# Three norms in one gathered step per tile, and a fourth PSUM bank for VectorE

**Trace summary.** How to read it: one execution, slowest core, us unless ns; L and a number is a source line. 1 busy time by engine, 2 the same in 40 slices (tenths; PEclk the granted TensorE clock), 3 DMA queues, 4 the chain that set the end, 5 groups by cost and what they waited for, 6 DMA issues and landing times. The chain is left out here.

```text
span 2041.0 us, 35234 instructions
## 1 busy us (share of the span) xinstructions
PE 1981.2 (97%) x8576; PEld 1558.3 (76%) x8576; DVE 1779.1 (87%) x6001; ACT 1562.2 (77%) x5388; POOL 1721.6 (84%) x1441
## 2 busy tenths in 40 slices
PE   3999999999999999999999999999999999999997
PEld 2777777777777777777777777777777777777776
DVE  4988988889888889888898888898888998888998
ACT  3777777777777777777777777787777777777776
POOL 1989888898888888888888888888888988888876
PEclk9999999999999999999999999999999999999999
DMA  7100111101111101111011111011110111110100
GB/s 192 37 20 23 39 40 40 37 5 39 39 40 37 24 19 40 39 40 37 5 38 39 40 37 28 15 40 39 40 37 10 33 39 40 38 33 10 40 2 2
DMA packets 52288, 71.13 MB, mean 35 GB/s; under 512 B 16353, under 2 KB 22098, under 8 KB 52082
## 3 DMA queue, kind: packets, MB, share of 16 engines
q1 hardware_dynamic: 52082, 68.89, 14.2%
HBM read 67.30 MB, written 1.57 MB: 34 GB/s over the span
## 5 line engine op out<-in xcount | busy, mean ns | idle before, releaser
L332 ACT ACTIVATE products<-inner,xrow 128x128 f32<-128x128 f32 x4992 | 1422.9, 375 | 411.0 <-PE inner L609 389.0
L488 DVE SCALAR_TENSOR_TENSOR part<-inner,xrow,part 128x128 f32<-128x128 f32 x4608 | 1302.0, 339 | 177.5 <-PE inner L609 167.0
L607 PE MATMUL inner<-wh,ph 128*128 128x512 f32 (+1 forms) x2560 | 1099.4, 429 | 21.3 <-DVE part L488 15.4
L245 POOL TENSOR_TENSOR wide<-wide,products 128x512 f32<-128x512 f32 (+1 forms) x768 | 947.4, 1250 | 112.6 <-ACT products L332 104.9
L608 PE MATMUL inner<-wl,ph 128*128 128x512 f32 (+1 forms) x2560 | 989.8, 387 | 0.0
L609 PE MATMUL inner<-wh,pl 128*128 128x512 f32 (+1 forms) x2560 | 989.0, 386 | 0.0
L607 PEld LDWEIGHTS inner<-wh,ph 128*128 128x128 f32 x2560 | 481.4, 188 | 173.9 <-DVE part L488 72.3
L608 PEld LDWEIGHTS inner<-wl,ph 128*128 128x128 f32 x2560 | 482.4, 188 | 127.5 <-issue 52.2
L609 PEld LDWEIGHTS inner<-wh,pl 128*128 128x128 f32 x2560 | 480.8, 188 | 93.5
L245 POOL TENSOR_TENSOR wide<-products 128x512 f32<-128x512 f32 x256 | 328.3, 1299 | 146.5 <-ACT products L332 144.2
L232 POOL TENSOR_TENSOR x<-x,xa 117x512 f32<-117x512 f32 (+1 forms) x220 | 282.8, 1305 | 41.2 <-DMA x<-x 41.2
(11 more groups left out here) (33 smaller groups left out, 531.8 us busy)
## 6 DMA issues: line engine op xcount, KB each, us to landing
x<-x SPq DMA_DIRECT2D x64, 546.0 KB
x<-x SPq DMA_DIRECT2D x32, 468.0 KB
xa<-x SPq DMA_DIRECT2D x32, 234.0 KB
ws<-w SPq DMA_DIRECT2D x8, 512.0 KB, 15.1
xrow<-xr SPq DMA_DIRECT2D x32, 78.0 KB, 1.8
out<-outb SPq DMA_DIRECT2D x96, 16.0 KB, 1.4
ws<-w SPq DMA_DIRECT2D x2, 448.0 KB, 14.7
w0s<-w0a SPq DMA_DIRECT2D x1, 351.0 KB
```

Source lines behind the costliest of these rows:

```text
L245: nc.gpsimd.tensor_tensor(sum_, before, products[:, (pair * GROUPS + g) % PRODUCT_SLOTS, cols], ALU.add).then_inc(adds, 1)
L332: ins = nc.scalar.activation(products[:, num % PRODUCT_SLOTS, cols], inner[POOL][num % ACT_SLOTS][:, cols], ACT.Copy, scale=xrow[i % 2][:, ...
L488: ins = nc.vector.scalar_tensor_tensor(to, source, scalar, sum_, ALU.mult, ALU.add)
L607: nc.tensor.matmul(to, ph[k][:, rows], high, start=True, stop=False)
```

**Old kernel.**

| | before |
|---|---|
| time, median of 3 runs | 2043.25 us (2042.4 to 2043.42) |
| the profiled execution: time, span | 2042.84 us, 2041.0 us |
| TensorE matmul busy | 1981.2 us, 97% |
| VectorE busy | 1779.1 us, 87% |
| ScalarE busy | 1562.2 us, 77% |
| GpSimd busy | 1721.6 us, 84% |
| granted TensorE clock, mean | 0.996 |

**Task.**

```python
def _cin_forward(x, ws, bs):          # x: 1024 x 39 x 16, three layers of 128 units
    b, m, D = x.shape
    prev = x
    logit = []
    for k in range(len(ws)):
        h = prev.shape[1]
        z = jnp.einsum('bmd,bhd->bdmh', x, prev).reshape(b, D, m * h)
        t = jnp.einsum('bdc,co->bdo', z, ws[k]) + bs[k]
        t = jnp.transpose(t, (0, 2, 1))
        norm = jnp.sqrt(jnp.sum(t * t, axis=(-2, -1), keepdims=True))
        t = t / norm
        logit.append(t)
        prev = t
    return jnp.sum(jnp.concatenate(logit, axis=1), axis=-1)
```

**Change tried.** The squared sums of layer 2 of tile i-1, layer 0 of tile i+1 and layer 1 of tile i go into one buffer of three parts. One product with ones, one square root and one run of four VectorE operations then treat all three. The sums and roots lie in `acc12`, in the columns that the layers don't hold at that time, so the bank `norms` is gone and VectorE's groups rotate over four banks. For this the turns of layer 2 (v = 2 and 3) are moved to step 7 of the next tile, and most other places in the order are moved as well. The totals get two buffers, and the outputs of layers 1 and 2 are written in one operation.

```diff
-DVE_SLOTS, ACT_SLOTS = 3, 2
+DVE_SLOTS, ACT_SLOTS = 4, 2
...
-TURN_AT = 5
-LAYER0_AT = [4, 6, 8, 16, 17, 21, 24]
-FEATURES_AT = {2: 10, 0: 28, 1: 32}
-SQUARE2_AT, LAYER1_AT, SQUARE0_AT, SQUARE1_AT, HIGH0_AT = 7, {15: 0, 26: 1}, 25, 28, 32
-ROOT_AT = {2: 11, 0: 29, 1: 33}
+TURN1_AT, TURN2_AT = {15: 0, 25: 1}, 7
+LAYER0_AT = [5, 7, 9, 12, 17, 18, 21]
+FEATURES_AT, ROOT_AT = 31, 32
+SQUARE2_AT, LAYER1_AT, SQUARE0_AT, SQUARE1_AT, HIGH0_AT = 10, {15: 0, 26: 1}, 23, 27, 35
-Z0_AT = {0: (0, 1, 2), 10: (3, 4), 15: (5,), 18: (6,)}
-OUTPUT_AT = {2: 14, 1: 38}
+Z0_AT = {0: (0, 1, 2), 5: (3,), 10: (4, 5), 15: (6,)}
+OUTPUT_AT = 38
-SCALE_AT = 20
+SCALE_AT = 33
-SUM_AT = {2: 30, 0: 106, 1: 115}
-CHAIN_AT = {2: 44, 0: 117, 1: 134}
-COLUMNS_AT = {2: 35, 0: 139, 1: 111}
-DIVIDE_AT, LOW0_AT = 121, 138
+SUM_AT = {2: 46, 0: 94, 1: 108}
+COLUMNS_AT = {2: 54, 0: 143, 1: 114}
+CHAIN_AT = 122
+DIVIDE_AT, LOW0_AT = 128, 141
...
-        total = [sb(f"total{e}", [128, UNITS]) for e in (DVE, POOL)]
+        total = [sb(f"total{e}", [128, 2, UNITS]) for e in (DVE, POOL)]
...
-        ssq = sb("ssq", [128, TB])
-        usum = [None, sb("usum1", [128, TB]), sb("usum2", [128, TB])]
-        rroot = sb("rroot", [128, TB])
-        half = sb("half", [128, TB])
-        refined = sb("refined", [128, TB])
-        rinv = [sb(f"rinv{k}", [128, TB]) for k in range(3)]
+        ssq = sb("ssq", [128, 3, TB])
+        usum = sb("usum", [128, 3, TB])
+        rroot = sb("rroot", [128, 3, TB])
+        half = sb("half", [128, 3, TB])
+        refined = sb("refined", [128, 3, TB])
+        rinv = sb("rinv", [128, 3, TB])
-        norms = bank("norms", (128, 2 * TB))
-        nrm, root = norms[:, 0:TB], norms[:, TB:2 * TB]
+        nrm = acc12[:, 0:3 * TB].rearrange("p (k b) -> p k b", k=3)
+        root = acc12[:, 3 * TB:6 * TB].rearrange("p (k b) -> p k b", k=3)
...
-        def norm_no(layer, i):
-
-            if layer == 0:
-                return 0 if i == 0 else i * 3 - 2
-            return i * 3 + layer + 1 - (i == TILES - 1)
-
-        def out12_no(layer, i):
-
-            return 2 * i + layer
+        def norms_of(e):
+
+
+            i = e - 1
+            return [k for k, j in ((0, i + 1), (1, i), (2, i - 1)) if 0 <= j < TILES]
+
+        def square_no(layer, i):
+
+            if layer == 0 and i == 0:
+                return 0
+            e = i + (1, 1, 2)[layer] - (layer == 0)
+            before = sum(len(norms_of(n)) for n in range(e))
+            order = [k for k in (2, 0, 1) if k in norms_of(e)]
+            return before + order.index(layer)
+
+        def span(e):
+            ks = norms_of(e)
+            return slice(ks[0], ks[-1] + 1)
...
-                nc.scalar.activation(root, nrm, ACT.Sqrt, scale=0.25).then_inc(root_ready, 1)
+                nc.scalar.activation(root[:, span(e), :], nrm[:, span(e), :], ACT.Sqrt, scale=0.25
+                                     ).then_inc(root_ready, 1)
...
                     if i > 0:
                         if n == SQUARE2_AT:
                             square2(i - 1)
-                        if n == ROOT_AT[2]:
-                            square_root(norm_no(2, i - 1))
                     if i + 1 < TILES:
                         if n == SQUARE0_AT:
                             square0(i + 1)
-                        if n == ROOT_AT[0]:
-                            square_root(norm_no(0, i + 1))
                         if n == HIGH0_AT:
                             high0(i + 1)
                     if n == SQUARE1_AT:
                         square1(i)
-                    if n == ROOT_AT[1]:
-                        square_root(norm_no(1, i))
+                    if n == ROOT_AT:
+                        square_root(i + 1)
                     if i == 0 and n in ROUND2_AT:
                         round_weights(1, ROUND2_AT.index(n))
                     multiply(i, n)
             square2(TILES - 1)
-            square_root(norm_no(2, TILES - 1))
+            square_root(TILES + 1)
 
         @block.vector
         def _(dve):
...
                 return ap.rearrange("p (b d) -> p b d", d=COLS)
 
             def over_columns(t):
-                return t[:].unsqueeze(2).to_broadcast([128, TB, COLS])
+                return t.unsqueeze(2).to_broadcast([128, TB, COLS])
 
             def scale(i):
                 dve.wait_ge(turned, (i + 1) * PAIRS)
-                wait(dve, ssq_ready, norm_no(2, i))
-                nc.vector.tensor_tensor(by_columns(sq[:]), by_columns(acc12[:]), over_columns(rinv[1]), ALU.mult
+                wait(dve, ssq_ready, square_no(2, i))
+                nc.vector.tensor_tensor(by_columns(sq[:]), by_columns(acc12[:]), over_columns(rinv[:, 1, :]), ALU.mult
                                         ).then_inc(scaled_ready, 1)
 
-            def square_sum(e):
-                dve.wait_ge(sq_ready, e + 1)
-                wait(dve, nrm_ready, e)
-                nc.vector.tensor_reduce(ssq[:], by_columns(sq[:]), AX.X, ALU.add).then_inc(ssq_ready, 1)
-
-            def norm_step(n, layer, i):
-
-                e = norm_no(layer, i)
+            def square_sum(layer, i):
+                dve.wait_ge(sq_ready, square_no(layer, i) + 1)
+                wait(dve, nrm_ready, (i, i + 1, i + 2)[layer])
+                nc.vector.tensor_reduce(ssq[:, layer, :], by_columns(sq[:]), AX.X, ALU.add).then_inc(ssq_ready, 1)
+
+            def norm_step(n, e):
+
+                ks = span(e)
                 if n == 0:
                     dve.wait_ge(root_ready, e + 1)
-                    ins = nc.vector.reciprocal(rroot[:], root)
+                    ins = nc.vector.reciprocal(rroot[:, ks, :], root[:, ks, :])
                 elif n == 1:
                     dve.wait_ge(chain, e * CHAIN + 1)
-                    ins = nc.vector.scalar_tensor_tensor(half[:], nrm, 0.25, rroot[:], ALU.mult, ALU.mult)
+                    ins = nc.vector.scalar_tensor_tensor(half[:, ks, :], nrm[:, ks, :], 0.25, rroot[:, ks, :],
+                                                         ALU.mult, ALU.mult)
                 elif n == 2:
                     dve.wait_ge(chain, e * CHAIN + 2)
-                    ins = nc.vector.tensor_tensor(refined[:], root, half[:], ALU.add)
+                    ins = nc.vector.tensor_tensor(refined[:, ks, :], root[:, ks, :], half[:, ks, :], ALU.add)
                 else:
                     dve.wait_ge(chain, e * CHAIN + 3)
-                    if layer > 0:
-                        wait(dve, out12_ready, out12_no(layer, i - 1))
-                    ins = nc.vector.reciprocal(rinv[layer][:], refined[:])
+                    wait(dve, out12_ready, e - 1)
+                    ins = nc.vector.reciprocal(rinv[:, ks, :], refined[:, ks, :])
                 ins.then_inc(chain, 1)
 
             def divide(i):
-                dve.wait_ge(chain, (norm_no(0, i) + 1) * CHAIN)
+                dve.wait_ge(chain, (i + 1) * CHAIN)
                 nc.vector.scalar_tensor_tensor(by_columns(acc0[:]), by_columns(acc0[:]), bias[:, 0:1],
-                                               over_columns(rinv[0]), ALU.add, ALU.mult).then_inc(prev0_ready, 1)
+                                               over_columns(rinv[:, 0, :]), ALU.add, ALU.mult).then_inc(prev0_ready, 1)
 
             def low0(i):
                 dve.wait_ge(ph_ready[0], i + 1)
...
 
                 pair = i * PAIRS + v
                 dve.wait_ge(macs, (pair + 1) * FIELDS)
-                wait(dve, turned, pair)
+                wait(dve, turned, pair - 1)
                 t = (FIELDS - 2) % GROUP
-                nc.vector.tensor_tensor(total[DVE][:], bank_of(i, v, GROUPS - 1)[:, t * UNITS:(t + 1) * UNITS],
+                nc.vector.tensor_tensor(total[DVE][:, v % 2, :], bank_of(i, v, GROUPS - 1)[:, t * UNITS:(t + 1) * UNITS],
                                         part[:, pair % 2, 0, :], ALU.add).then_inc(total_ready[DVE], 1)
 
             def merge_groups(i, v):
                 pair = i * PAIRS + v
                 dve.wait_ge(merged_ready, pair + 1)
-                wait(dve, turned, pair)
-                nc.vector.tensor_reduce(total[POOL][:], merged[:, pair % 2, :].rearrange("p (t o) -> p o t", t=GROUP),
+                wait(dve, turned, pair - 1)
+                nc.vector.tensor_reduce(total[POOL][:, v % 2, :], merged[:, pair % 2, :].rearrange("p (t o) -> p o t", t=GROUP),
                                         AX.X, ALU.add).then_inc(total_ready[POOL], 1)
 
             def between(i, n):
...
                     low1(i, LOW1_AT[n])
                 if n == SCALE_AT and i > 0:
                     scale(i - 1)
+                if 0 <= n - CHAIN_AT < CHAIN:
+                    norm_step(n - CHAIN_AT, i + 1)
                 for layer, j in ((2, i - 1), (0, i + 1), (1, i)):
                     if not 0 <= j < TILES:
                         continue
                     if n == SUM_AT[layer]:
-                        square_sum(norm_no(layer, j))
```

(77 more changed lines are left out.)

**Forecast.** TensorE, busy for 97% of the span, was taken to bound the kernel. From 2043 us, 11 us of net work and 37 us of waits came off and 1 us of new waits was added: 1996 us, range 1980 to 2014.

**After the run.** The kernel now needs 15.3% more time.

The changed kernel takes 2356.07 us (2350.0 to 2360.41, 4 runs) against 2043.32 us before: 1.153 times as long, 95% interval 1.1514 to 1.1546. The forecast was 1996 us, range 1980 to 2014.

The account below looks back on a forecast made before the run.

Parts of the forecast that it names:

- work taken from TensorE's queue: Norm products on TensorE: 34 instead of 96, 14 us saved less 3 us for wider ones, net 11 us.
- waits that stop it: TensorE's weight loads idling for VectorE's multiply-adds: nearly all of 37 us to go, with 1 or 2 us of new waits.
- its term for new waits: TensorE waiting for ScalarE's two banks as it runs faster: 1 or 2 us lost, entered as 1 us.
- The rival that the forecast named: VectorE waits for ScalarE's square root at group 31: 2 us in each of 32 tiles, 2059 us; slower had chance 0.06.
- Norm steps: TensorE's norm products: 62 fewer at about 0.23 us each give 14 us.
- the wider ones: Remaining norm products on TensorE, up to 96 columns instead of 32: 0.1 us more each, 3 us in all.
- Stalls: Gaps in TensorE's weight loads behind VectorE's bursts: 27 us plus 10 us, nearly all of the 37 us to go.
- the large gap: Once a tile in TensorE's weight loads: 0.91 us against a usual 0.04; 31 times 0.87 is 27 us.
- the one behind the total: 32 gaps in TensorE's weight loads behind the total of GpSimd's groups: 10 us by the same subtraction.
- The fourth bank: One more bank for VectorE's groups: about 1.5 us of slack, more than the 0.9 us stall.
- VectorE's norm chain: VectorE's norm operations: three chains per tile become one, helping nearly all of 37 us of stalls to go.

**Why the prediction was wrong.**

It forecast 1996 us, range 1980 to 2014, and the kernel took 2356.07 us. The main cause is SyncE's order of issue. SyncE stores layer 2's output and, behind that in the same order, loads x for the next tile. The output of layer 2 used to be written by GpSimd at step 14 of 40; the gathered step writes it together with layer 1's, at step 38. The load behind that store can only be issued then, two steps before the products that read it are due, and it takes some 15 us until they start (1119.35 to 1134.35 in the tile read). TensorE's next layer 0 waits for these products: it stood still for 259.7 us in 30 waits. With the load put ahead of the store and nothing else changed, the kernel took 2029.79 us; with only the output moved to step 38 in the kernel before, that one went from 2042.78 to 2402.14 us (one run). Both directions are shown, and the same swap of load and store in the kernel before changed nothing (2043.07 us).

Point by point:

- The forecast counted two things, work taken from TensorE's queue and waits that stop it. That frame held but for the clock; the step that failed is its term for new waits. It looked for them at ScalarE's and VectorE's banks alone, allowed 1 or 2 us, and never followed SyncE's loop, though the change moves the output from step 14 to 38 and SyncE's store waits for that output. In its place stood 259.7 us of waiting for the late load, and the slower clock behind it.
- The rival that the forecast named, VectorE standing still for the square root at step 31 and a time of 2059 us, is a real wait, 27.4 us in 33 waits, but not what made the kernel slow: with the load put first the wait is still there, 27.7 us, and the kernel took 2029.79 us.
- The Trainium skill, "Trainium Architecture — The Big Picture", section "Inside one NeuronCore", says that each engine has its own instruction stream and that they meet only through semaphores. The trace agrees: SyncE's stream stood up to 69.5 us at one semaphore wait, with a load behind it that didn't need that output.
- The clock was not in the sum. In the gap the granted clock fell from 1.00 to 0.50, and stayed there for the first 4.3 us of matmuls behind it (1135.75 to 1140). The 326 us between the changed kernel and the one with the load first are 10.9 us in each of 30 tiles: 8.7 us of waiting and, by estimate, about 2 us of matmuls at half speed.
- The Trainium skill, "TensorE: Matmul & The Clock Gate", section "Wait — 56ns, not 53.3ns?", gives 426.7 ns from start to start for 512 columns at 1.2 GHz and 215.7 ns at 2.4 GHz. The trace agrees for the first (0.43 us) and has 0.23 us for the second, in a kernel where a weight load stands before each product; the measured 0.23 us decides here.
- Norm steps: forecast 14 us for 62 fewer at 0.23 us each, less 3 us for the wider ones. A step of 96 columns took the same 0.23 us, so 14 us is the better figure for the work alone.
- Stalls: forecast 37 us back, nearly all. The 37 us were read from the idle time of the weight loads, and that is more than TensorE lost. By the starts of the matmuls, three products took 1.44 us across the large gap and 0.84 us across the one behind the total, where 0.68 us is usual; the 0.92 us above that, in 31 tiles, are some 29 us, an estimate from one tile.
- The fourth bank gave 30.7 us with the gathered norms (2060.46 to 2029.79 us); what it would give with the old norms was not measured. But gathering the norms in these places first added stalls: with three banks and the load ahead, the kernel took 2060.46 us, 17.7 us more than before in spite of the 14 us of work saved, so the added stalls cost some 32 us by estimate. Bank and added stalls nearly cancel, and the 13 us of gain that were left are about the work saved.
- The forecast also argued that VectorE's norm chain, its four small operations per norm, shrinks from three to one per tile. That was right in busy time, and wrong as an argument for shorter stalls: with the load first, four operations of 0.76, 0.25, 0.25 and 0.74 us, with 0.87 us of waiting for the root ahead of them, stand close together, just before the division (0.75 us) and the total of GpSimd's groups (1.09 us), with two 0.67 us operations some 4 us behind. VectorE's sum fell from 1779.1 to 1754.1 us in the three-bank kernel, and TensorE's weight loads waited 116.2 us for its multiply-adds instead of 72.3. So the sum does not tell the stall; which part of the burst holds TensorE up was not separated.
- Together: 1996 us would have needed 47 us of gain. With the load put right it was 13 us, and 27 us (2015.9 us) with the chain and the division four multiply-adds later as well. Whether the rest can be had was not tried.

**What to carry to other kernels.**

When a change moves the moment at which a result is written, find every queue that stores it and read what stands behind that store: a load that needs nothing of it will wait all the same. Put loads that feed the next tile ahead of stores, or see that the store's wait always ends first. And price a burst of small operations where it stands, with the wait in front of it, not by its sum over the kernel: gathering three steps into one saved work and still cost time until banks and places in the order made up for it. Size a stall by the starts of the matmuls, not by the idle time of the weight loads.

**What the runs showed of the hardware.**

- One product with ones, in fp32, costs TensorE's queue 0.23 us whether it has 32 columns (before) or 96 (after).
- The load of x for a tile, issued at 1119.35, let GpSimd start at 1134.35. No engine worked from 1129 to 1134, and the rate in that stretch was 103 GB/s, below the 178 GB/s of the 8 us before it: it read 205 GB/s from 1129 to 1130 and then 138, 57, 76 and 39 GB/s in the microseconds up to 1134. The load has a like tail where nothing waits for it: before, 208 GB/s from 1026 to 1028, then 93, 55 and 15 GB/s in steps of 2 us up to 1034.
- During a gap of 8.49 us in TensorE's work the granted clock fell to 0.50. It read 1.00 from 1121 to 1129, with TensorE busy for 6.27 of 8 us, and again from 1140 on.
